# Score operands in halves, four projections spread among the score products, and a first block prepared inside the loop, in a conditioned attention and MLP block

### What is the reference?

```python
qkv = (x @ qkv_w).reshape(b, n, 3, H, D)
scores = einsum('bhnd,bhmd->bhnm', q, k) * D ** (-0.5)
attn = softmax(where(node_mask, scores, -inf), axis=-1)
attn_out = einsum('bhnm,bhmd->bhnd', attn, v) @ proj_w + proj_b
ada = silu(c @ ada1_w + ada1_b) @ ada2_w + ada2_b        # six rows per sequence
x = x + gate_msa * (layernorm(attn_out) * (1 + scale_msa) + shift_msa)
h = gelu(x @ fc1_w + fc1_b)
x = x + gate_mlp * (layernorm(h @ fc2_w + fc2_b) * (1 + scale_mlp) + shift_mlp)
```

### Which lines change?

- The ones row of the queries and the three rows for the maxima are issued ahead of the stacked queries, in more and shorter pieces; the queries of the first eight heads are stacked in two halves of 512 tokens, with the first key stack between them.
- The last four query projections (items 8 to 11), which ran ahead of the front, are put in single steps among its uses, and their middle parts move from VectorE to ScalarE; the front has 24 uses instead of 26.
- The tensors that pass through DRAM for the reciprocals have an outermost size of 16 in their DMAs where it was 8, and the rows of the projection weights are put in the same order by the host's preparation of the inputs; the reciprocals' way out and in are issued at separate places, and stores of finished rows are issued ahead of the maxima.
- The projections of blocks 0 and 1 come two steps earlier; the first MLP block is transposed inside the last four steps, both its halves through bank 6; in MLP blocks 0 and 1 the projection of a later block comes after the second half of the second matmul instead of ahead of it.

```diff
@@ -44,7 +44,7 @@
 CHUNKS = 8
 ROWS = 100
 ONE_ROW, MAX_ROW = 96, 97
-LEAD_USES = 26
+LEAD_USES = 24
 FASTER = 4
 WARM_UP = 9
 SPLIT_LAG = 4
...
@@ -221,8 +222,8 @@
         bank_of = {it: n % 8 for n, it in enumerate(ITEMS)}
         ITEMS_FIRST = 6
         WEIGHTS_AT = 33
-        PROJECT_AT = STEPS - 10
-        X1T_BANK = ((6, 0), (6, 7))
+        PROJECT_AT = STEPS - 12
+        X1T_BANK = ((6, 6), (6, 7))
         FC1_BANK = (0, 1, 6, 7)
         NORMS = [(0, 0, (0, 4)), (0, 1, (0, 4)), (0, 2, (0, 4)), (1, 0, (0, 4)), (0, 3, (0, 4)), (1, 1, (0, 4)),
                  (1, 2, (0, 4)), (1, 3, (0, 2)), (1, 3, (2, 4))]
@@ -266,23 +267,24 @@
 
 
 
-        ORDER = [("item", 8, 0), ("item", 9, 0), ("item", 10, 0), ("item", 11, 0), ("uses", LEAD_USES - 4), ("ada1",),
-                 ("uses", 1), ("sum",), ("uses", 1), ("silu",), ("uses", 2)]
-
-        def walk(on_item, on_use, **others):
+        ORDER = [("uses", 4), ("item", 8, 0), ("uses", 2), ("item", 8, 1), ("uses", 1), ("split", 8),
+                 ("uses", 3), ("item", 9, 0), ("uses", 2), ("item", 9, 1), ("uses", 1), ("split", 9),
+                 ("uses", 3), ("item", 10, 0), ("uses", 2), ("item", 10, 1), ("uses", 1), ("split", 10),
+                 ("uses", 2), ("ada1",), ("item", 11, 0), ("uses", 1), ("sum",), ("item", 11, 1), ("uses", 1), ("split", 11),
+                 ("silu",), ("uses", 1)]
+
+        def walk(**does):
 
             used = 0
             for what, *arg in ORDER:
-                if what in ("ada1", "sum", "silu"):
-                    others.get(what, nothing)()
+                if what != "uses":
+                    does.get(what, nothing)(*arg)
                     continue
-                for _ in range(arg[-1]):
-                    on_use(used)
+                for _ in range(arg[0]):
+                    does.get("use", nothing)(used)
                     used += 1
-                if what == "item":
-                    on_item(arg[0])
-
-        RECIP_AT = tuple(use_of["transpose", 2 * v + 4] - 3 for v in range(2))
+
+        RECIP_AT = (use_of["transpose", 4] - 3, use_of["transpose", 6] - 8)
 
         def weights(n):
...
@@ -494,10 +498,6 @@
             for b in range(NB):
                 sp.dma_start(kst[ONE_ROW:ONE_ROW + 1, :, b, :],
                              mbias[0:1, b:b + 1, S - KB:S].to_broadcast([1, H, KB])).then_inc(rows_dma, 16)
-            sp.dma_start(kst[MAX_ROW:ROWS, :, :, :],
-                         ones[0:1, None, :].to_broadcast([1, (ROWS - MAX_ROW) * H * NB * KB // S, S])).then_inc(rows_dma, 16)
-            sp.dma_start(qst[ONE_ROW:ONE_ROW + 1, :, :],
-                         ones[0:1, None, :].to_broadcast([1, UNITS * 4, S])).then_inc(rows_dma, 16)
 
             def stack_q(b, c, products):
                 sp.wait_ge(lo_done, SPLITS.index(("q", b, c, 1)) + 1)
@@ -505,6 +505,16 @@
                     sp.dma_start(qst[n:ONE_ROW:PRODUCTS, H * b + HC * c:H * b + HC * (c + 1), :],
                                  qsp[:, (2 * b + c) % 3, Q_PARTS[n], :]).then_inc(q_dma[2 * b + c], 16)
 
+            def stack_q_half(half, signal):
+                sp.wait_ge(lo_done, SPLITS.index(("q", 0, 0, half)) + 1)
+                at = slice(BLK * half, BLK * (half + 1))
+                for n in range(PRODUCTS):
+                    sp.dma_start(qst[n:ONE_ROW:PRODUCTS, 0:HC, at], qsp[:, 0, Q_PARTS[n], at]).then_inc(signal, 16)
+
+            def one_rows(heads):
+                sp.dma_start(qst[ONE_ROW:ONE_ROW + 1, heads, :].rearrange("o h (k t) -> o (h k) t", t=BLK),
+                             ones[0:1, None, 0:BLK].to_broadcast([1, 2 * (heads.stop - heads.start), BLK])).then_inc(rows_dma, 16)
+
             def k_rows(c, signal):
                 for n, part in enumerate(K_PARTS):
                     sp.dma_start(kst[n:ONE_ROW:PRODUCTS, HC * c:HC * (c + 1), :, :],
@@ -514,14 +524,19 @@
                 sp.wait_ge(lo_done, SPLITS.index(("k", c)) + 1)
                 k_rows(c, k_dma[c])
 
-            stack_q(0, 0, range(PRODUCTS))
+            one_rows(slice(0, HC))
+            for row in range(MAX_ROW, ROWS):
+                sp.dma_start(kst[row:row + 1, :, :, :].rearrange("o h b t -> o h (b t)"),
+                             ones[0:1, None, 0:NB * KB].to_broadcast([1, H, NB * KB])).then_inc(rows_dma, 16)
+            stack_q_half(0, q_half)
             stack_k(0)
+            stack_q_half(1, q_dma[0])
+            stack_q(0, 1, range(PRODUCTS))
+            one_rows(slice(HC, UNITS * 4))
             sp.dma_start(cTs[:, :, :], cT.rearrange("(k p) b -> p k b", p=P)).then_inc(ada_loaded, 16)
             sp.dma_start(wa1s[:, :, :], wa1.rearrange("(k p) n -> p k n", p=P)).then_inc(ada_loaded, 16)
             sp.dma_start(ba1s[:, :], ba1).then_inc(ada_loaded, 16)
-            stack_q(0, 1, range(PRODUCTS))
             stack_k(1)
-            stack_q(1, 0, range(3))
 
             def load_modulation():
...
@@ -570,15 +585,22 @@
             def rows_back(v):
 
                 rows = ot_dram[bass.ds(2 * v, 2), :, :].rearrange("g (i r) t -> (g i) r t", r=2 * D)
-                sp.dma_start(denom[:, :], rows[:, D, :].rearrange("h (s t) -> h s t", t=HC * S // P)).then_inc(den_dma, 16)
-                sp.dma_start(numer[:, :], rows[:, 0:D, :]).then_inc(nd_dma, 16)
-
-            def reciprocals_back(v, wait=sp.wait_ge):
+                sp.dma_start(denom[:, :], rows[:, D, :].rearrange("h (s t) -> s h t", t=HC * S // P)).then_inc(den_dma, 16)
+                sp.dma_start(numer[:, :], rows[:, 0:D, :].rearrange("h d t -> d h t")).then_inc(nd_dma, 16)
+
+            def reciprocals_out(v, wait=sp.wait_ge):
                 wait(recip_done, v + 1)
                 back = recip_dram[bass.ds(v, 1), :, :].rearrange("o h t -> (o h) t")
-                sp.dma_start(back, denom[:, :]).then_inc(recip_dma, 16)
+                sp.dma_start(back.rearrange("h (s t) -> s h t", t=HC * S // P), denom[:, :]).then_inc(recip_dma, 16)
+
+            def reciprocals_in(v, wait=sp.wait_ge):
                 wait(recip_dma, 16 * v + 16)
-                sp.dma_start(recips[:, :], back[:, None, :].to_broadcast([HC, D, S])).then_inc(nd_dma, 16)
+                back = recip_dram[bass.ds(v, 1), :, :].rearrange("o h t -> (o h) t")
+                sp.dma_start(recips[:, :], back[None, :, :].to_broadcast([D, HC, S])).then_inc(nd_dma, 16)
+
+            def reciprocals_back(v, wait=sp.wait_ge):
+                reciprocals_out(v, wait)
+                reciprocals_in(v, wait)
 
             def rows_stored(v):
...
@@ -606,50 +628,52 @@
                 sp.reg_load(r, flag[0:1, 0:1])
                 with sp.If_eq(r, 0):
                     stack_maxima(0)
-                    stack_q(1, 0, range(3, PRODUCTS))
+                    stack_q(1, 0, range(PRODUCTS))
                     load_w1()
                     stack_maxima(1)
                     stack_q(1, 1, range(PRODUCTS))
+                    rows_out(0)
                     stack_maxima(2)
-                    rows_out(0)
                     load_modulation()
                     for stacked in k_dma:
                         sp.wait_ge(stacked, 16 * len(K_PARTS))
                     load_x(0)
                     load_x(1)
+                    rows_out(1)
                     stack_maxima(3)
-                    rows_out(1)
                     rows_stored(0)
                     for b in range(NB):
                         sp.wait_ge(q_dma[b + 1], N_Q)
                     rows_back(0)
                     load_w2()
                     modulation_out()
+                    rows_out(2)
+                    reciprocals_out(0)
                     stack_maxima(4)
-                    rows_out(2)
-                    reciprocals_back(0)
+                    reciprocals_in(0)
                     modulation_back()
+                    rows_out(3)
                     stack_maxima(5)
-                    rows_out(3)
                     rows_stored(1)
                     rows_back(1)
                     mlp_loads()
+                    reciprocals_out(1)
+                    rows_out(4)
+                    reciprocals_in(1)
                     stack_maxima(6)
-                    rows_out(4)
-                    reciprocals_back(1)
+                    rows_out(5)
                     stack_maxima(7)
-                    rows_out(5)
                     rows_stored(2)
                     rows_back(2)
+                    reciprocals_back(2)
                     rows_out(6)
-                    reciprocals_back(2)
                     rows_out(7)
                     rows_stored(3)
                     rows_back(3)
                     reciprocals_back(3)
                     results()
                 with sp.If_ne(r, 0):
-                    stack_q(1, 0, range(3, PRODUCTS))
+                    stack_q(1, 0, range(PRODUCTS))
                     stack_q(1, 1, range(PRODUCTS))
                     load_modulation()
                     load_w1()
...
```

(119 more changed lines are left out.)

### Where does the old version spend its time?

How to read it: one execution, slowest core, us unless ns; L and a number is a source line. 1 busy time by engine, 2 the same in 40 slices (tenths; PEclk the granted TensorE clock), 3 DMA queues, 4 the chain that set the end, 5 groups by cost and what they waited for, 6 DMA issues and landing times.

```text
span 265.8 us, 3937 instructions
## 1 busy us (share of the span) xinstructions
PE 244.9 (92%) x1431; PEld 154.2 (58%) x1431; DVE 185.1 (70%) x403; ACT 131.7 (50%) x182; POOL 73.1 (28%) x89
## 2 busy tenths in 40 slices
PE   6899797999999999799999979989999999999960
PEld 2364354434434434244252568879889988988960
DVE  3366899869877998768429139620996599699773
ACT  1163100457856778869949489102931194159000
POOL 0245501101013401681295031292021512042011
PEclk9999979579999999979999999999999999999996
DMA  6979995619592757736242333240000200020211
GB/s 185 273 159 214 230 224 123 208 39 203 179 318 83 151 184 141 255 84 174 79 137 110 69 100 89 76 158 2 0 0 4 79 0 2 0 79 2 80 43 46
DMA packets 19114, 30.46 MB, mean 115 GB/s; under 512 B 3858, under 2 KB 12210, under 8 KB 18961
## 3 DMA queue, kind: packets, MB, share of 16 engines
q1 hardware_dynamic: 18799, 30.08, 42.4%
q10 hardware_dynamic: 290, 0.07, 0.1%
HBM read 15.52 MB, written 6.43 MB: 83 GB/s over the span
## 4 chain that ended last, share of the span: by engine, by line
PE 60%; DVE 19%; DMA 7%; issue 6%; ACT 3%; POOL 3%; SPq 0%; DVEq 0%; POOLq 0%
PE PS L883 9%; PE PS L865 9%; PE PS L872 8%; DVE nmax L1269 7%; PE PS L1013 7%; PE PS L1015 6%; PE PS L1014 6%; PE PS L931 5%; PE PS L825 5%; DVE hidden_low L1349 4%; DMA r_qst<-nmT 4%; DMA r_x<-in_xT 3%; DVE stats L1301 2%; DVE y L1315 2%; POOL r_attn L703 2%
## 5 line engine op out<-in xcount | busy, mean ns | idle before, releaser
L1269 DVE TENSOR_REDUCE nmax<-PS 128x2 f32<-128x512 f32 x128 | 80.5, 685 | 12.9 <-PE PS L865 12.7
L1116 ACT ACTIVATE r_x<-PS 128x1024 f32<-128x1024 f32 x64 | 62.6, 1024 | 28.4 <-PE PS L872 27.8
L865 PE MATMUL PS<-kst,r_qst 97*128 97x256 bf16 x256 | 48.1, 294 | 2.0 <-DVE nmax L1269 1.7
L865 PEld LDWEIGHTS PS<-kst,r_qst 97*128 97x128 bf16 x256 | 22.7, 103 | 43.9 <-DVE nmax L1269 26.9
L872 PE MATMUL PS<-r_qst,kst 100*128 100x512 bf16 x128 | 39.4, 395 | 2.7 <-DMA r_qst<-nmT 2.5
L1013 PE MATMUL PS<-w_high,hidden_high 128*128 128x256 f32 x128 | 37.1, 290 | 1.1 <-DVE hidden_low L1349 1.1
L1149 ACT ACTIVATE hidden<-PS,b1s 128x512 f32<-128x512 f32 x32 | 22.1, 690 | 31.2 <-PE PS L1015 28.6
L1349 DVE TENSOR_TENSOR hidden_low<-hidden,hidden_high 128x512 fp32r<-128x512 f32 x32 | 23.7, 744 | 19.1 <-ACT hidden_high L1150 18.4
L883 PE MATMUL PS<-r_x,vaug 128*32 128x512 f32 x256 | 36.2, 633 | 0.0
L1014 PE MATMUL PS<-w_low,hidden_high 128*128 128x256 f32 x128 | 36.2, 283 | 0.0
L1015 PE MATMUL PS<-w_high,hidden_low 128*128 128x256 f32 x128 | 36.2, 283 | 0.0
(11 more groups left out here) (81 smaller groups left out, 301.7 us busy)
## 6 DMA issues: line engine op xcount, KB each, us to landing
r_qst<-r_split SPq DMA_DIRECT2D x24, 256.0 KB, 5.6
attention_rows<-r_ots SPq DMA_DIRECT2D x8, 512.0 KB, 3.3
r_x<-in_xT SPq DMA_DIRECT2D x4, 512.0 KB, 7.8
x_block<-in_x SPq DMA_DIRECT2D x4, 512.0 KB, 6.4
r_split<-attention_rows SPq DMA_DIRECT2D x4, 512.0 KB
r_split<-reciprocals SPq DMA_DIRECT2D x4, 512.0 KB
kst<-r_split SPq DMA_DIRECT2D x12, 128.0 KB, 6.4
r_attn<-in_wa SPq DMA_DIRECT2D x1, 1536.0 KB, 7.8
```

Of the source, the lines that this page charges most:

```text
L865: return nc.tensor.matmul(bank, at_head(qst[0:MAX_ROW, :, P * tile:P * (tile + 1)], 16 * b + 4 * g + i), at_head(kst[0:MAX_ROW, :, b, :], ...
L1116: nc.scalar.activation(probs[:, k % 4, :, :], PS[:, 2 * slot_:2 * slot_ + 2, :], ACT.Exp, scale=float(D) ** -0.5).then_inc(signal, 1)
L1269: nc.vector.tensor_reduce(nmax[:, u % 2, 2 * pr:2 * pr + 2, qt], PS[:, 4 + n % 3, :].rearrange("p (i t) -> p i t", i=2), AX.X, ALU.max, ne ...
```

### How long did it take before?

| | |
|---|---|
| time, median of 3 runs | 266.13 us (263.88 to 266.8) |
| time of the profiled execution | 267.3 us |
| its span | 265.8 us |
| PE / DVE / ACT / POOL busy | 92% / 70% / 50% / 28% |
| mean granted TensorE clock | 0.959 of full speed |

### What did the forecast say?

TensorE was taken to set the end almost everywhere. From 266.1 us the sum took 4.7, 2, 1.5 and 0.5 us and added 0.4, about 257.8 us; with a little less overlap in front, 258 us, range 252.5 to 264.

### What happened to the run time?

The kernel now needs 3.1% less time.

The changed kernel takes 257.13 us (median of 4 runs, 256.43 to 258.08); the kernel before took 266.47 us beside it. The ratio is 0.9685, 95% interval 0.9634 to 0.9735: faster by about 8.4 us. The forecast was 258 us. The profiled execution of the kernel before was a slow one, 267.3 us long, and that of the kernel after the fastest of its four, so the two profiles lie further apart (11.3 us of span) than the kernels do.

The account below looks back on a forecast made before the run.

Parts of the forecast that it names:

- The front: Ahead of the loop: keys issue about 2 us earlier, uses begin at about 23 us, loop near 40.5 us; 4.5 to 5 us gained.
- the sum: Whole kernel: 266.1 - 4.7 - 2 - 1.5 - 0.5 + 0.4, about 257.8 us, taken as 258 us.
- The loop's own products are the same: In the loop: the products stay unchanged, and two uses more in it cost about 0.4 us.
- faster reciprocals help only a wait of 0.9 us ahead of the first projection and the one in block 0: Loop and first MLP block: faster reciprocals help only these two waits; 0.5 us in the sum.
- The end of the loop: Transposition to first MLP matmul: 3.7 us becomes 1.1 us; with transpositions paid inside the loop, about 2 us gained.
- Block 0: First MLP block: the projection at 173.7 us, moved behind the second half of the matmuls, no longer waits for reciprocals; 1.5 us.
- The ways to a slower end: Front, first loop steps and first MLP block: key wait, low clock, VectorE blocked on last reciprocal; 269 us, slower 0.07.

### Why was the prediction right in its time and wrong in one of its terms?

The forecast was 258 us, and 257.13 us were measured. The main cause is two parts, and neither does it alone. One is the earlier loop: with all of the front put back the kernel took 261.4 us and its loop started at 46.0 instead of 41.0 us. The other is the new route of the reciprocals through DRAM, its transfers with 16 outermost rows and the order of issues built on them: with that put back the kernel took 263.2 us and its loop was 3.7 us longer. Which of the two is larger is not settled: by the ratios to the kernel before, the front is worth 3.8 us, the route 6.2 and the end of the loop 1.8, each good to 2 us or so; in the profiles, one execution each, the spans are longer by 5.5, 4.0 and 2.0 us when the part is put back. The three sum to 11.8 or 11.5 us, where the whole change gave 8.4 us. That the profiles of before and after differ by 11.3 us does not confirm the sum, since the one of before took 267.3 us, above the median, and the one of after 256.4 us, below it. The intervals are too wide to say whether the parts overlap.

- *The front: first use at about 23 us, loop from 40.5 us, 4.5 to 5 us gained.* Right: 22.9 and 41.0 us, the loop starts 4.7 us earlier, and by the ratios 3.8 us were lost when the front was taken back. Both conditions that the sum assumed were needed: with the queries stacked whole, TensorE waited 5.7 us for the keys and the kernel took 261.4 us; with the keys early but the projections ahead of the uses, it reached the first use at 28.4 us and took 261.5 us.
- *The loop's own products are the same, so only two uses more, 0.4 us, and faster reciprocals help only a wait of 0.9 us ahead of the first projection and the one in block 0, 0.5 us together.* This is the step that failed, a mis-sized term: the sum gave the route 0.5 us, and it is worth 4.0 us of span, or 6.2 us by the ratios. The kernel before shows the reason: the 24 KB of maxima landed 7.4 us after their issue, behind 2 MB of reciprocals and modulation, and TensorE waited 1.5 us. That wait stands in the trace of before, and the sum left it out; the prediction spoke of the flight of the maxima only ahead of the first step (2.9 us). With the route put back TensorE waited 1.9 and 0.6 us for maxima and 0.6 us ahead of the first projection, 3.0 of the 3.7 us, at full clock. The shapes are what mattered most: given to the kernel before alone, in its old order of issues, they shortened the loop by 3.0 us, while the new order with the old shapes held the maxima up for a wait of 3.8 us and the kernel took 264.0 us.
- *The end of the loop, 2 us.* The gap between the last products and the first MLP matmul went from 3.06 to 1.20 us. The sum took the stretch from the first transposition to the MLP from 3.7 down to 1.1 us and called 2 us of the 2.6 gained, which leaves 0.6 us for the transpositions now paid inside the loop; there are two, of 0.65 us each, so about 1.2 us is left. The traces agree: with transpositions and projections put back and all else kept, loop and gap together are 1.2 us longer. The kernel then took 258.1 us: 1.0 us by the medians, 1.8 by the ratios and 2.0 us of span for both moves, where 3.5 us had been forecast.
- *Block 0, 1.5 us.* It went from 28.73 to 27.34 us, so 1.4 us, but only 0.8 of it is the projection's new place: with the old place and the new route it took 28.14 us. The wait of 0.9 us that the sum put ahead of the first projection is this one: in the kernel before TensorE stood 0.9 us ahead of the projection at 173.7 us, and under 0.2 us ahead of the first one at 135 us. So the forecast counted one wait at two places and gave it 1.5 us here.
- *The ways to a slower end: TensorE waits for the keys and its clock is granted low, and VectorE hangs on the last reciprocal.* The wait for the keys was 1.1 us, and the low stretch at the start of the loop was shorter than before, not longer. VectorE was in danger from another side. The faster route brings the last normalisation on GpSimd into the middle of VectorE's norm, and a one-line wait in the change keeps it out. Two kernels that differ in that line alone took 263.9 us without it and 258.1 us with it, on two chips; by their ratios to the kernel before that is 3.6 us, and block 0 took 32.3 and 28.1 us. The prediction did not look at that line.

So part of the hit is luck. The gains of the sum come to 8.3 us, and 8.4 us were measured by the ratio, but they are made up otherwise: the route has 4 to 6 us where the sum gave 0.5, the end of the loop and block 0 have 2 us where it gave 3.5, and parts that come to more than 11 us one by one gave 8.4 us together. What stays open is why they do: with the front alone the kernel before gained 2.3 us (interval 0.8 to 3.8) where the profiles keep 4.0 us up to the MLP; and how much of the difference between two runs is the granted clock, which went from 0.961 to 0.993 among runs of the kernel before that took 263.0 to 268.8 us.

### What carries over to other kernels?

A small transfer that gates the critical engine can pay for bulk issued ahead of it: look up its flight (7.4 us for 24 KB here) before a term of "unchanged" work is set to zero. When a producer gets faster, ask what its consumer now runs beside; here the faster reciprocals alone left the time of the kernel before where it was (265.6 against 265.8 us), since a GpSimd product now ran beside VectorE's norm; the one-line wait that keeps it out is worth 4.2 us of block 0. An early operand and a free engine have to come together: either alone was worth nothing in the front (261.4 and 261.5 us, as with neither).

### What did the runs show of the hardware?

- A GpSimd `tensor_tensor` over 128x1024 fp32 elements (2.4 us) held VectorE instructions on 128x4 elements that came after it until it ended: 2.37 and 2.34 us instead of 0.16.
- The store of 32 KB of reciprocals landed in 2.5 us with 16 outermost rows and in 3.8 us with 8, and the 1536 KB of the modulation, which did not change its shape, in 8.8 instead of 11.2 us. With the shapes as the only change to the kernel before it was 2.2 and 7.6 us. While the last 512 KB of reciprocals came in, the 16 DMA engines were busy to 0.54 with 8 rows and to 1.01 with 16.
- The kernel whose TensorE waited 5.7 us in the front had the lower level of the clock there (granted 0.50 from 28 to 32 us, 0.63 us per use instead of 0.38) and none at the start of the loop, where both the kernel before and the changed one had it.
